# First experts' routing weights spread by transfers; layer norms centred by a matrix product, the following RMS norm taken from the same variance

## What was changed

Routed experts: for the first chunk the weights are spread by the product as before. For the other three the transposed weights are copied out of PSUM as rows, written to DRAM, and read back by one transfer per step that gives 128 partitions from four rows, repeated 32 times; the repeats are the outermost dimension, so that partition p takes expert p % 4, and the weights of the experts are laid out to match. Eight buffers of 128x512 take turns. VectorE multiplies by the buffer in SBUF in place of a PSUM bank.

Norms: the mean product's matrix becomes the identity minus 1/128, so that the product gives the deviations, which stay in PSUM banks 0 to 3 and are read there by ScalarE and VectorE; the subtraction goes. Norm 2 has no square, no product and no ScalarE table load of its own: both inverse roots come from norm 1's variance, the second in `z0`, and norm 1's VectorE part does six instructions per chunk. The dense products that write banks 0 to 3 wait for the norm to have read them.

```diff
-        sel1[:, 4 * kb + p // 32, kb, p] = 1.0
+        sel1[:, 4 * kb + p % 4, kb, p] = 1.0
...
+    c[:, K_CENTER:K_CENTER + 128] = np.eye(128) - 1.0 / 128
...
+    w1 = x["L0_ffn_w1"].reshape(KB1, 4, DM, 32).transpose(2, 0, 3, 1)
...
 def pe_norm(pe, k, rms):
-                    pe.matmul(bank[c][:, :], const(K_MEAN, 128), X[:, tok(c)], start=True, stop=True)
+                    pe.matmul(bank[c][:, :], const(K_CENTER, 128), X[:, tok(c)], start=True, stop=True)
...
 def act_norm(act, k, rms):
-                    act.wait_ge(dev_ready, ln_index[k] * NCH + c + 1)
-                act.activation(sq[:, tok(c)], X[:, tok(c)] if rms else dev[:, tok(c)], ACT.Square)
+                    act.wait_ge(mean_ready, ln_index[k] * NCH + c + 1)
+                act.activation(sq[:, tok(c)], X[:, tok(c)] if rms else bank[c][:, :], ACT.Square)
...
-                link(act, act.activation(y0[:, tok(c)], bank[4 + c][:, :], ACT.Abs_reciprocal_sqrt,
-                                         bias=eps[:, rms:rms + 1]))
+                act.activation(y0[:, tok(c)], bank[4 + c][:, :], ACT.Abs_reciprocal_sqrt, bias=eps[:, rms:rms + 1])\
+                    .then_inc(guess_in, 1)
+                if k == 1:
+                    act.activation(z0[:, tok(c)], bank[4 + c][:, :], ACT.Abs_reciprocal_sqrt,
+                                   bias=eps[:, 3:4], scale=ONE_RMS).then_inc(guess_in, 1)
+                act.wait_ge(guess_in, NCH * norm_index[k] + c + 1 + (NCH if k > 1 else c + 1 if k == 1 else 0))
                 act.activation(sq[:, tok(c)], y0[:, tok(c)], ACT.Square).then_inc(guess_ready, 1)
+                if k == 1:
+                    act.activation(xn_tok(c), z0[:, tok(c)], ACT.Square).then_inc(both_ready, 1)
...
 def dve_norm(dve, k, rms):
-            if not rms:
-                for c in range(NCH):
-                    dve.wait_ge(mean_ready, ln_index[k] * NCH + c + 1)
-                    dve.tensor_tensor(dev[:, tok(c)], X[:, tok(c)], bank[c][:, :], SUB).then_inc(dev_ready, 1)
...
-                    dve.scalar_tensor_tensor(X[:, tok(c)], dev[:, tok(c)], -0.5, y, MUL, MUL).then_inc(normed, 1)
+                    dve.scalar_tensor_tensor(X[:, tok(c)], dev, -0.5, y, MUL, MUL).then_inc(normed, 1)
+                if k == 1:
+                    z = z0[:, tok(c)]
+                    dve.wait_ge(both_ready, c + 1)
+                    rsqrt_step(dve, z, xn_tok(c), bank[4 + c][:, :], EPS_BOTH / ONE_RMS, 3.0 / ONE_RMS)
+                    dve.scalar_tensor_tensor(xn_tok(c), dev, norm_w[:, 0:1], z, MUL, MUL).then_inc(xn_ready, 1)
...
 def sp_moe1(sp):
+            for c in range(1, NCH):
+                sp.wait_ge(cw_copied, c)
+                sp.dma_start(cw_dram[:, tok(c)], cw_rows[:, tok(c)]).then_inc(cw_out, 16)
+            sp.wait_ge(cw_out, 16 * (NCH - 1))
+            for r, (c, kb) in enumerate(steps1[KB1:]):
+                if r >= NWB:
+                    sp.wait_ge(scaled, KB1 + r - NWB + 1)
+                sp.dma_start(spread_w[r % NWB],
+                             spread(cw_dram[4 * kb:4 * kb + 4, tok(c)], 0, 32)).then_inc(spread_in[r % NWB], 16)
...
 def pe_moe1(pe):
-                pe.wait_ge(normed, c + 1)
+                pe.wait_ge(normed, max(c, min(n, 2)) + 1)
...
-                if n >= 3:
-                    pe.wait_ge(scaled, n - 2)
-                pe.matmul(bank[spread_bank[n % 3]][:, :], sel1[:, kb, :], cw_halves[:, tok(c)],
-                          start=True, stop=True).then_inc(spread_ready, 1)
+                if n < KB1:
+                    if n >= 3:
+                        pe.wait_ge(scaled, n - 2)
+                    pe.matmul(bank[spread_bank[n % 3]][:, :], sel1[:, kb, :], cw_halves[:, tok(c)],
+                              start=True, stop=True).then_inc(spread_ready, 1)
...
 def dve_moe1(dve):
             for g in range(NCH):
                 dve.wait_ge(cwt_ready, g + 1)
+                if g:
+                    dve.tensor_copy(cw_rows[:, tok(g)], bank[4 + g % 2][0:E1, :]).then_inc(cw_copied, 1)
                 dve.tensor_copy(cw_halves[:, tok(g)], bank[4 + g % 2][:, :]).then_inc(cwt_split, 1)
...
-                    dve.wait_ge(spread_ready, n + 1)
+                    if n < KB1:
+                        dve.wait_ge(spread_ready, n + 1)
+                        w = bank[spread_bank[n % 3]][:, :]
+                    else:
+                        m = n - KB1
+                        dve.wait_ge(spread_in[m % NWB], 16 * (m // NWB + 1))
+                        w = spread_w[m % NWB]
...
-                    dve.tensor_tensor(hidw[n % 3], hid[(n + 1) % 3], bank[spread_bank[n % 3]][:, :], MUL)\
-                        .then_inc(scaled, 1)
+                    dve.tensor_tensor(hidw[n % 3], hid[(n + 1) % 3], w, MUL).then_inc(scaled, 1)
...
 def pe_proj(pe, n):
-                pe.wait_ge(normed, NCH * (2 + n) + c + 1)
+                pe.wait_ge(normed if n else xn_ready, NCH * 2 * n + c + 1)
```

More of the change, by code:

```diff
@@ L39 @@
 EPS_LN, EPS_RMS = 1e-5, 1e-6
+EPS_BOTH, ONE_RMS = EPS_LN * EPS_RMS, 1.0 + EPS_RMS
 MAGIC = 12582912.0
@@ L48 @@
 K_MRE, K_MIM, K_LROW, K_JROW, K_SEL = 1, 2, 3, 36, 68
-K_MEAN, K_HEAD, K_ID, K_CAUS, K_BAND, K_MAGIC, K_LATE, K_N = 72, 200, 328, 456, 584, 712, 745, 873
+K_MEAN, K_HEAD, K_ID, K_CAUS, K_BAND, K_MAGIC, K_LATE, K_CENTER, K_N = \
+    72, 200, 328, 456, 584, 712, 745, 873, 1001
 P_TOP, P_MAGIC, P_LAST, P_EXPONENT, P_ONE, P_Q, P_TURN, P_QUARTER, P_SIN, P_HALF_SIN, P_RE, P_IM = range(12)
@@ L135, in lay_out @@
     a["r1_b"] = np.broadcast_to(x["L0_ffn_router_b"], (128, E1))
-    a["m1_w1"] = np.concatenate([x["L0_ffn_w1"].transpose(1, 0, 2).reshape(DM, -1),
+    w1 = x["L0_ffn_w1"].reshape(KB1, 4, DM, 32).transpose(2, 0, 3, 1)
+    a["m1_w1"] = np.concatenate([w1.reshape(DM, -1),
                                  x["L0_ffn_sw1"].transpose(1, 0, 2).reshape(DM, -1)], 1)
-    a["m1_b1"] = np.concatenate([x["L0_ffn_b1"].reshape(KB1, 128), x["L0_ffn_sb1"].reshape(KBS, 128)]).T
-    w2 = np.concatenate([x["L0_ffn_w2"].reshape(KB1, 128, DM), x["L0_ffn_sw2"].reshape(KBS, 128, DM)])
+    b1 = x["L0_ffn_b1"].reshape(KB1, 4, 32).transpose(0, 2, 1)
+    a["m1_b1"] = np.concatenate([b1.reshape(KB1, 128), x["L0_ffn_sb1"].reshape(KBS, 128)]).T
+    w2 = x["L0_ffn_w2"].reshape(KB1, 4, 32, DM).transpose(0, 2, 1, 3)
+    w2 = np.concatenate([w2.reshape(KB1, 128, DM), x["L0_ffn_sw2"].reshape(KBS, 128, DM)])
     a["m1_w2"] = w2.transpose(1, 0, 2).reshape(128, -1)
@@ L186, in build @@
         work = sb("work", [128, 4 * T + 256])
-        dev, sq, y0 = (work[:, n * T:(n + 1) * T] for n in range(3))
+        z0, sq, y0 = (work[:, n * T:(n + 1) * T] for n in range(3))
         wts = {name: sb("w_" + name, list(dram[name].shape)) for name in dram
@@ L192, in build @@
         bank = [banks[:, i, :] for i in range(8)]
-        eps = sb("eps", [128, 3])
+        eps = sb("eps", [128, 4])
         ssm_bias = sb("ssm_bias", [128, MH])
@@ L264, in build @@
         mean_ready = sem("mean_ready")
-        dev_ready = sem("dev_ready")
+        both_ready, xn_ready, guess_in = sem("both_ready"), sem("xn_ready"), sem("guess_in")
         square_ready = sem("square_ready")
@@ L281, in pe_norm @@
                     pe.wait_ge(resid_ready, NCH * resid_index[k] + c + 1)
-                    pe.matmul(bank[c][:, :], const(K_MEAN, 128), X[:, tok(c)], start=True, stop=True)\
+                    pe.matmul(bank[c][:, :], const(K_CENTER, 128), X[:, tok(c)], start=True, stop=True)\
                         .then_inc(mean_ready, 1)
             for c in range(NCH):
-                pe.wait_ge(square_ready, NCH * k + c + 1)
+                pe.wait_ge(square_ready, NCH * norm_index[k] + c + 1)
                 pe.matmul(bank[4 + c][:, :], const(K_MEAN, 128), sq[:, tok(c)], start=True, stop=True)\
@@ L294, in act_norm @@
                 if rms:
[L295 to L298, removed]
-                else:
-                    act.wait_ge(dev_ready, ln_index[k] * NCH + c + 1)
-                act.activation(sq[:, tok(c)], X[:, tok(c)] if rms else dev[:, tok(c)], ACT.Square)\
+                    act.wait_ge(resid_ready, NCH * resid_index[k] + c + 1)
+                else:
+                    act.wait_ge(mean_ready, ln_index[k] * NCH + c + 1)
@@ L302, in act_norm @@
+                act.activation(sq[:, tok(c)], X[:, tok(c)] if rms else bank[c][:, :], ACT.Square)\
                     .then_inc(square_ready, 1)
             for c in range(NCH):
-                act.wait_ge(var_ready, NCH * k + c + 1)
-                link(act, act.activation(y0[:, tok(c)], bank[4 + c][:, :], ACT.Abs_reciprocal_sqrt,
-                                         bias=eps[:, rms:rms + 1]))
+                act.wait_ge(var_ready, NCH * norm_index[k] + c + 1)
+                act.activation(y0[:, tok(c)], bank[4 + c][:, :], ACT.Abs_reciprocal_sqrt, bias=eps[:, rms:rms + 1])\
+                    .then_inc(guess_in, 1)
@@ L307, in act_norm @@
+                if k == 1:
```

(65 more changed lines are left out.)

## The program it belongs to

```python
x = _layernorm(x + ssm(x))                       # norm 0
# first experts: 64 routed of width 32, the best 8 per token, and 2 shared of width 256
tw, ti = top_k(softmax(xf @ router_w + router_b), 8)
tw = tw / sum(tw)
for e in range(64):
    h = silu(xf @ W1[e] + B1[e]) @ W2[e] + B2[e]
    routed += sum(where(ti == e, tw, 0))[:, None] * h
x = _layernorm(x + routed + shared)              # norm 1
h = x + global_latent_attn(rmsnorm(x, norm1_w))  # norm 2
h = h + local_gqa_attn(rmsnorm(h, norm2_w))      # norm 3
x = _layernorm(x + h)                            # norm 4
# second experts: 8 of width 512, the best one per token; then a last layer norm
```

## Baseline

| what | us |
|---|---|
| median of 3 timed runs (760.32 to 762.03) | 761.07 |
| the profiled execution's own time | 757.71 |
| its span in the trace | 755.9 |
| TensorE busy over the span | 610.1 |
| VectorE busy | 453.7 |
| ScalarE busy | 402.5 |

### Its profile

How to read it: one execution, slowest core, us unless ns; L and a number is a source line. 1 busy time by engine, 2 the same in 40 slices (tenths; PEclk the granted TensorE clock), 3 DMA queues, 4 the chain that set the end, 5 groups by cost and what they waited for, 6 DMA issues and landing times.

```text
span 755.9 us, 12006 instructions
## 1 busy us (share of the span) xinstructions
PE 610.1 (81%) x4672; PEld 331.6 (44%) x4672; DVE 453.7 (60%) x927; ACT 402.5 (53%) x514; POOL 119.8 (16%) x132
## 2 busy tenths in 40 slices
PE   3978996889999997797999999949599955068990
PEld 1436775445888883142222222214233325057770
DVE  8999999883887877584130222256615675006665
ACT  4721110744777777446999999943466533023330
POOL 0100000760000003012000000000500001723654
PEclk9997998999999999787999999988699986579996
DMA  5007002100000006015500000000561101162521
GB/s 199 0 3 161 16 5 74 54 0 1 1 0 1 1 1 260 13 50 194 185 19 1 29 29 1 22 7 21 172 213 69 37 19 32 49 226 84 168 91 35
DMA packets 33405, 48.11 MB, mean 64 GB/s; under 512 B 13885, under 2 KB 20029, under 8 KB 32541
## 3 DMA queue, kind: packets, MB, share of 16 engines
q1 hardware_dynamic: 29332, 36.26, 14.8%
q0 software_dynamic: 3632, 10.90, 4.3%
q10 hardware_dynamic: 384, 0.20, 0.1%
HBM read 34.80 MB, written 10.34 MB: 60 GB/s over the span
## 4 chain that ended last, share of the span: by engine, by line
PE 52%; DVE 24%; issue 8%; ACT 7%; DMA 4%; POOL 3%; SPq 2%; ACTq 0%; POOLq 0%; DVEq 0%
PE banks L1408 5%; ACT work L1440 4%; PE banks L240 4%; PE banks L1647 4%; PE banks L241 4%; PE banks L242 4%; PE banks L1394 3%; PE banks L1657 3%; DVE work L312 2%; PE banks L1465 2%; PE banks L1469 2%; DVE work L311 2%; PE banks L1384 2%; PE banks L1484 2%; POOL x_sorted L1736 2%
## 5 line engine op out<-in xcount | busy, mean ns | idle before, releaser
L1440 ACT ACTIVATE work<-banks 128x1536 f32<-128x1536 f32 x96 | 133.0, 1462 | 8.5 <-PE banks L1394 8.2
L1526 DVE COPY arena<-banks 128x512 f32<-128x512 f32 (+2 forms) x40 | 23.4, 584 | 114.5 <-PE banks L1408 80.6
L1408 PE MATMUL banks<-work,arena 128*32 128x512 f32 x576 | 76.3, 604 | 0.0
L927 ACT ACTIVATE arena<-banks,w_m_b 128x512 f32<-128x512 f32 x64 | 44.1, 690 | 29.5 <-PE banks L242 29.5
L990 DVE TENSOR_TENSOR arena<-arena,banks 128x512 f32<-128x512 f32 x64 | 43.9, 688 | 18.9 <-ACT arena L927 18.5
L240 PE MATMUL banks<-half 128*128 128x512 f32 x128 | 52.2, 408 | 1.3 <-DVE half L903 1.3
L1394 PE MATMUL banks<-half 32*128 32x512 f32 x288 | 48.3, 495 | 3.9 <-ACT work L1440 2.7
L241 PE MATMUL banks<-half 128*128 128x512 f32 x128 | 49.9, 390 | 0.0
L242 PE MATMUL banks<-half 128*128 128x512 f32 x128 | 49.9, 390 | 0.0
L1070 POOL TENSOR_TENSOR half<-work,half 128x512 fp32r<-128x512 f32 x10 | 13.6, 1355 | 224.3 <-ACT half L1254 224.3
L1516 ACT ACTIVATE work<-banks 128x688 f32<-128x688 f32 (+1 forms) x48 | 35.5, 739 | 24.8 <-PE banks L1469 24.5
(11 more groups left out here) (283 smaller groups left out, 1264.6 us busy)
## 6 DMA issues: line engine op xcount, KB each, us to landing
half<-q_parts SPq DMA_DIRECT2D x32, 256.0 KB, 3.8
q_parts<-half SPq DMA_DIRECT2D x16, 256.0 KB, 4.0
arena<-in_rope SPq DMA_DIRECT2D x2, 1536.0 KB, 8.3
arena<-arena SPq DMA_DIRECT2D x48, 64.0 KB, 2.1
half<-k_parts SPq DMA_DIRECT2D x16, 128.0 KB, 2.9
x_sorted<-in_empty SPq DMA_DIRECT2D x1, 1950.0 KB, 14.1
arena<-x_sorted SPq DMA_DIRECT2D x15, 130.0 KB, 3.5
w_m_w<-in_m_w SPq DMA_DIRECT2D x1, 1280.0 KB, 5.4
```

Source lines behind the costliest of these rows:

```text
L927: act.activation(hid[(n + 1) % 3], bank[(n + 1) % 3][:, :], ACT.Silu, bias=m1_b1[:, kb:kb + 1])\
L1408: ins = pe.matmul(bank[6 + o % 2][32 * kv:32 * kv + 32, :], vt[0][:, NQT * b + kt, kv, :], ring(4 * u + kv, 1), start=(kt == 0), stop=(kt ...
L1440: act.activation(ring(3 * m, 3).rearrange("p (k c) -> p k c", k=3), banks[:, b:b + 3, :], ACT.Exp, scale=HD ** -0.5).then_inc(exp_done, 1)
```

## Timing with the edit

The kernel now needs 1.3% less time.

The changed kernel takes 751.43 us (median of four executions, 750.38 to 754.29) against 761.55 us for the kernel before, timed beside it: a ratio of 0.9872, with a 95% interval of 0.9839 to 0.9905. The prediction was 752 us.

What follows compares the result with a forecast made beforehand. TensorE was taken to set the pace in the routed experts. The terms -10 + 1.6 + 0.9 - 1.4 gave about -9 us; likeliest 752 us, range 747 to 758.

Steps and rivals of the forecast that it cites:

- The routed steps: Routed experts: spreading product gone from 48 of 64 steps, 1.58 us per step becomes 1.37 us, about -10 us.
- The three row copies: Ahead of the routed loop: three VectorE copies of weight rows, 0.65 us each, delay the first spreading product, +1.6 us.
- The removed subtraction: Norms: brings nothing, since the variance products already begin where the mean products end.
- The joined norm: Norms 1 and 2: only the last chunk counts; VectorE's 24 instructions end at 314.0 instead of 315.4 us, -1.4 us.
- The first norm and the logits: Centred values hold banks 0 to 3, so a first dense product and the last logits slide later, +0.9 us.
- That the transfers keep up because eight are in flight: Routed loop: each step needs 256 KB in 1.37 us; counted on less than 1.85 us because eight are in flight.
- The feared case: Routed loop: transfers flow as the 1950 KB one, 1.85 us per step, kernel ends about 775 us; slower overall had chance 0.12.

Runs made afterwards that it cites:

- the second comparison: The changed kernel run again with no edit, against the kernel before: 748.86 us against 759.40 us, ratio 0.9861 (0.9835 to 0.9887).

## Afterwards

### Why the prediction was right

The main cause of the gain: the product that spread the routing weights is gone from TensorE in 48 of 64 steps. The routed stretch fell from 108.3 to 98.3 us in all four traces that have the transfers with eight buffers and the repeats outermost, and stayed at 108.3 us with the new norms alone. With the transfers alone the kernel took 753.05 us against 759.40 us; with the norms alone 759.18 us.

- **The routed steps, forecast -10 us: right.** TensorE set the pace at seven products of 0.226 us; six make 1.36 us, and the trace after shows weightings exactly 1.36 us apart. The stretch became 10.0 us shorter. VectorE, with two instructions per step, did fit under it.
- **The three row copies, forecast +1.6 us: right, a little large.** From the first transpose to the first spreading product it takes 5.0 us, before 3.7 us: +1.3 us. The forecast gave 0.65 us for each, which makes 1.95 us, and did not say why it took 1.6. In the trace after they lengthen VectorE's row of copies by 0.60 us each, 1.8 us; some 0.45 us of it falls into a wait for the transposes that VectorE had before.
- **The removed subtraction, forecast nothing: nearly right, it gives 0.4 us.** The centring and variance products follow each other without a gap in both traces (286.04 and 289.48 us after), as the forecast said. But it looked at TensorE alone. ScalarE's squares waited for the subtraction and held back its first guess, which now starts 4.50 us behind the first centring product in place of 4.89 us.
- **The joined norm, forecast -1.4 us: right.** From the last bias product to the first rotation it takes 30.1 us, before 31.8 us: -1.7 us. The first chunk is ready far sooner, but the projections wait for the last. The forecast start of the VectorE part was 0.3 us too late: one further ScalarE instruction stands ahead of it, not two, and the subtraction's 0.4 us comes off.
- **The first norm and the logits, forecast +0.9 us: this step failed.** A dense product does slide behind the third normed chunk: it starts 13.0 to 13.6 us after the first centring product in the three traces of the new norm at full clock, where it started at 10.6 and 12.2 us. But the last logits do not end later for it; they end at 17.7 to 18.2 us in place of 18.3 and 18.8 us. In the kernel before they waited for the fourth normed chunk, ready at 17.2 us there; now that is ready at 15.2 to 15.9 us, and all logits run in one go behind the product. The forecast left out that the norm itself gets quicker. Its last VectorE instruction now reads the deviations from PSUM, and takes 0.69 us where it took 0.98 us while GpSimd was splitting weights in SBUF; from the first refining step to the last normed chunk it takes 9.6 us instead of 10.9 us. In the three traces of the new first norm that keep the full clock from 142 to 166 us, the stretch to the first transpose is 40.6, 41.0 and 41.1 us, against 42.4 and 43.0 us in the two traces of the old norm, which both have some us at half clock. So the loss of 0.9 us does not show; what part of the difference is the norm and what the clock is left open.
- **That the transfers keep up because eight are in flight: right in its outcome, not in its reason, and so in part luck.** The feared case, that they flow as one large transfer of 1950 KB did and a step takes 1.85 us, did not come. But the transfers issued in the loop land 1.55 us apart, more than a step has (1.36 us, or 1.43 us with the pauses between chunks). Having eight in flight does not make them faster: with four buffers they land 1.56 us apart. It is the eight filled ahead, during the first chunk's 16 steps, that cover the difference. They begin with 7.9 us to spare and end with 2.0 us; with four buffers the spare time was used up and the stretch grew by 5.0 us. And with the four rows outermost and the 32 repeats inside them the stretch took 141.9 us.

By stretches the change gives -10.0 + 1.3 - 1.7 = -10.4 us before the first norm is counted; measured were 10.1 us and, in the second comparison, 10.5 us. The forecast of about -9 us differs mostly by the term that failed. Not settled is how the norms' share adds up: alone they gave nothing measurable (ratio 0.9999, 0.9970 to 1.0028), beside the transfers 748.86 us stand against 753.05 us without them. The stretches give the norms 1.7 us. Single executions move by more than that: the stretch from the first rotation of the keys to the end took 434.2 us in one and 438.1 us in another with the same code in it.

### What to carry to other kernels

Where one engine is busy without a gap and a cheap part of its work is only a copy or a broadcast, hand that part to an idle queue, and count the step from the rows: the products left times their spacing, then the next engine's own load. Ask of the transfers two things: do all engines work on one (here the order of the source's dimensions decided between sixteen and four), and does one take less time than a step; if not, the buffers filled ahead must cover the whole loop's shortfall. And where a wait is removed beside a busy engine, look at every engine that it held: TensorE showed nothing of the subtraction, ScalarE 0.4 us.

### What the runs showed of the hardware

- The granted clock of TensorE behind the same code changed between executions of one program: 0.50 for 12 us from 150 to 162 us in one, 1.00 from 142 to 166 us in the next, with the stretch to the first transpose at 46.4 and 40.6 us. Two single traces can't be subtracted without looking at the clock of each stretch.
- Transfers of 2 KB rows read again and again from the same 8 KB kept the transfer engines busy for 0.94 to 1.01 of the time at 160 to 210 GB/s. When the rope tables and the empty rows were loaded, the same trace shows 436 GB/s at a share of 1.04 in a 2 us stretch. The same 2 KB rows took a median of 84 ns each where only four transfer engines worked at a time, and 175 ns with sixteen. So the size of the row alone is not what costs; what the sixteen share was not tried.
- A VectorE instruction with two tensor operands in SBUF took 0.98 us beside GpSimd's splits and 0.69 us once one of its operands lay in PSUM. The one just ahead of it kept both operands in SBUF and still took 1.02 us there, but 0.69 us in the next norm, where GpSimd was mostly idle. The Trainium skill, GPSIMD Engine Reference, Specifications, says that GpSimd shares its SBUF interfaces with VectorE and contends with instructions that have two SBUF inputs; these numbers agree.
